# A graph network in three edge passes: a 26-step ring of gathers for pass three, and another order of matmuls in pass two

**Profile.** How to read it: one execution, slowest core, us unless ns; L and a number is a source line. 1 busy time by engine, 2 the same in 40 slices (tenths; PEclk the granted TensorE clock), 3 DMA queues, 4 the chain that set the end, 5 groups by cost and what they waited for, 6 DMA issues and landing times.

```text
span 1926.9 us, 32188 instructions
## 1 busy us (share of the span) xinstructions
PE 1681.3 (87%) x8504; PEld 1343.3 (70%) x8504; DVE 1551.2 (81%) x5686; ACT 1146.3 (59%) x2662; POOL 1149.5 (60%) x1214
## 2 busy tenths in 40 slices
PE   7997898999898898989888888888988888897886
PEld 4665777777777777777667666677777777676775
DVE  7788999999999999999888888888756555565664
ACT  5656888888888888888556555556632222222221
POOL 4004777777777777775344444443537777777773
PEclk9998999999999999999999999999999999999998
DMA  4236999999999999999899999999866666666663
GB/s 153 77 110 202 322 340 337 345 323 340 343 337 330 342 345 335 334 345 332 258 333 328 334 324 327 326 328 322 278 209 209 197 194 203 189 205 194 198 203 104
DMA packets 212888, 522.87 MB, mean 271 GB/s; under 512 B 40519, under 2 KB 41952, under 8 KB 212581
## 3 DMA queue, kind: packets, MB, share of 16 engines
q1 hardware_dynamic: 144309, 367.78, 56.2%
q0 software_dynamic: 53856, 127.06, 22.2%
q10 hardware_dynamic: 14544, 25.97, 4.2%
HBM read 290.08 MB, written 233.96 MB: 272 GB/s over the span
## 4 chain that ended last, share of the span: by engine, by line
PE 30%; POOL 8%; issue 7%; DMA 3%; DVE 3%; ACT 0%; DVEq 0%; SPq 0%; POOLq 0%; ACTq 0%
PE bank L1223 10%; PE pair L1239 8%; POOL out L618 4%; PE bank L1265 4%; PE bank L1212 3%; DMA out<-osb,idx_out 2%; PE bank L1268 2%; PE bank L1219 1%; POOL hd L553 1%; POOL vout L553 1%; DMA xin<-in_x 1%; POOL olo L553 1%; POOL msg L553 1%; PE bank L1253 1%; DVE osb L782 1%
## 5 line engine op out<-in xcount | busy, mean ns | idle before, releaser
L1223 PE MATMUL bank<-W,hT 128*128 128x256 f32 x3136 | 744.9, 381 | 0.0
L1223 PEld LDWEIGHTS bank<-W,hT 128*128 128x128 f32 x3136 | 598.6, 191 | 86.2
L553 POOL DMA_INDIRECT xe<-in_x,idx_ends_sb x396 | 376.3, 950 | 122.1 <-issue 116.4
L553 POOL DMA_INDIRECT msg<-states,idx_slots x254 | 242.2, 953 | 317.7 <-PE pair L1239 203.6
L1239 PE MATMUL pair<-msg,S 128*128 128x258 f32 x904 | 283.9, 396 | 58.5 <-issue 52.2
L553 POOL DMA_INDIRECT vv<-node_table,idx_tab x198 | 187.3, 946 | 206.4 <-DMA node_table<-tab 124.3
L674 DVE TENSOR_TENSOR osb<-bank,xin 128x512 f32<-128x512 f32 x392 | 269.3, 687 | 22.7 <-PE bank L1223 21.1
L686 DVE BATCH_NORM_STATS2 st<-xin 128x6 f32<-128x256 f32 x784 | 274.1, 412 | 12.3 <-DMA xin<-in_x 12.0
L1212 PE MATMUL bank<-ident,xn 128*128 128x128 f32 x1568 | 211.0, 278 | 76.6 <-ACT xn L1052 76.6
L1212 PEld LDWEIGHTS bank<-ident,xn 128*128 128x128 f32 x1568 | 174.3, 141 | 134.7 <-ACT xn L1052 127.4
L1036 ACT ACTIVATE msg<-pair 1x258 f32<-1x258 f32 x449 | 165.6, 369 | 160.1 <-PE pair L1239 147.0
(11 more groups left out here) (169 smaller groups left out, 2318.0 us busy)
## 6 DMA issues: line engine op xcount, KB each, us to landing
xin<-in_x SPq DMA_DIRECT2D x196, 512.0 KB, 6.2
out<-osb SPq DMA_DIRECT2D x196, 512.0 KB
states<-vout SPq DMA_DIRECT2D x198, 258.0 KB, 4.6
rows<-states SPq DMA_DIRECT2D x198, 258.0 KB, 3.7
states<-msg SPq DMA_DIRECT2D x99, 258.0 KB, 7.6
own_x<-xe ACTq DMA_DIRECT2D x99, 256.0 KB
xe<-own_x SPq DMA_DIRECT2D x99, 256.0 KB, 3.2
xe<-in_x,idx_ends_sb POOLq DMA_INDIRECT x396
```

The lines of the kernel that those rows point to most:

```text
L553: pool.indirect_dma_start(out=to, out_offset=None, in_=table, in_offset=bass.IndirectOffsetOnAxis(ap=index, axis=0), bounds_check=bound, o ...
L1223: last = t.matmul(mm[k][:, j * D:(j + 1) * D], hT[:, d % 2, k, o:o + P], W123[:, c, :], start=False, stop=j == 1 and c == DC - 1)
```

**Starting point.**

| what | value |
|---|---|
| median time of three runs | 1924.61 us |
| the profiled execution's own time, and its span | 1928.65 us, 1926.9 us |
| PE, DVE, ACT, POOL busy over the span | 87%, 81%, 59%, 60% |
| stretch 1000 to 1250 us (pass two among it): PE busy, DMA share | 218.64 us, 0.97 |
| stretch 1350 to 1400 us (late tiles): PE busy, DMA share, GB/s | 47.37 us, 0.89, 280 |
| stretch 1450 to 1600 us (pass three): PE busy, POOL busy, DMA share | 129.01 us, 114.64 us, 0.65 |
| mean of one gather and of one scatter on POOL from 1330 to 1910 us | about 970 ns, 1001 ns |

**Task.**

```python
h = relu(layernorm(x))                 # x: 100000 x 256
# three GCN layers without a nonlinearity between them, over 25000 edges sorted by dst, plus self loops:
#   h = segment_sum((h @ W)[src] * norm) + b      (W1, W2, W3 are 256 x 256)
x = x + gcn(gcn(gcn(h)))
h = relu(layernorm(x))
x = x + h @ Wm      # Wm is zero except where an edge has src < 256 and dst < 256
```

**Change tried.** The ring of pass three has 26 buffers instead of 15. The new buffers lie in tensors whose contents are no longer needed by then, for which several small tensors are joined; the first twelve buffers use semaphores of earlier passes. GpSimd issues 26 steps' gathers ahead of pass three. In the pass, the other 73 steps are no longer gathered one to a step: each of the first 95 scatters has zero or one step of gathers ahead of it, spread evenly. Ten late tiles instead of seven stand ahead of pass three, so pass two has 49 tiles in its 99 steps. On TensorE a tile's second product half is issued at the start of the next step that has a tile, or, if a step of pass two without a tile comes first, between the two sums of that step.

```diff
-LATE = 7
-DEEP = 15
+LATE = 10
+DEEP = 26
...
+        def gathers_ahead_of(t):
+
+            return DEEP if t == 0 else min(STEPS, DEEP + t * (STEPS - DEEP) // (STEPS - SLOTS) + 1)
...
                     elif e == 2 * STEPS:
 
-                        for ahead in range(e, e + DEEP):
-                            gather_states(ahead)
-                    elif e + DEEP - 1 < 3 * STEPS:
-                        gather_states(e + DEEP - 1)
+                        for ahead in range(DEEP):
+                            gather_states(e + ahead)
                 if edge_pass(es[4]) == 3:
...
+                    for ahead in range(gathers_ahead_of(t), gathers_ahead_of(t + 1)):
+                        gather_states(2 * STEPS + ahead)
 
                     pool.wait_ge(fin_ready, t + 1 + 4)
...
+            half_done = []
+
+            def second_half():
+
+                if half_done:
+                    dense(half_done.pop(), 1)
...
-                if is_dense(back(d, 2)):
-                    dense(d - 2, 1)
+                if d is not None:
+                    second_half()
                 if k2 == 3:
                     edge_transposes(e2)
                 if k1:
                     sums(e1, 0)
                 if is_dense(back(d, 1)):
                     dense(d - 1, 0)
+                    half_done.append(d - 1)
+                elif k1 == 2:
+                    second_half()
```

More of the change, by code:

```diff
@@ L85, in gnn @@
         iota = sb("iota", [P, HALF + 2], F16)
[L86 to L89, removed]
+        products = sb("products", [P, 6 * DC * D])
+        W1_, W2_, W3_, WT1_, WT2_, W23 = (products[:, k * DC * D:(k + 1) * DC * D].rearrange("p (c n) -> p c n", c=DC) for k in range(6))
+        W, WT = [W1_, W2_, W3_], [WT1_, WT2_]
         W123 = sb("W123", [P, DC, D])
@@ L99, in gnn @@
         dnat = sb("dnat", [P, HT], I32)
-        hilof = sb("hilof", [P, 2, HT])
         olo = sb("olo", [P, RING, 2 * P], F16)
@@ L118, in gnn @@
         Wm = W[0]
-        idx_ends_sb = sb("idx_ends_sb", [P, STEPS, 4], I32)
-        idx_tab = sb("idx_tab", [P, STEPS, 2], I32)
         idx_slots = sb("idx_slots", [P, STEPS, 2], I32)
@@ L126, in gnn @@
         prev_sb = sb("prev_sb", [P, STEPS, 2], I32)
+        tables = sb("tables", [P, 6 * STEPS + 3 * HT])
+        idx_ends_sb = tables[:, 0:4 * STEPS].bitcast(I32).rearrange("p (a k) -> p a k", k=4)
+        idx_tab = tables[:, 4 * STEPS:6 * STEPS].bitcast(I32).rearrange("p (a k) -> p a k", k=2)
+        hilof = tables[:, 6 * STEPS:6 * STEPS + 2 * HT].rearrange("p (k n) -> p k n", k=2)
+        below = tables[:, 6 * STEPS + 2 * HT:6 * STEPS + 3 * HT]
         col_sb = sb("col_sb", [P, TILES], I32)
@@ L170, in gnn @@
         t1 = rows[:, slot_rows:slot_rows + 4 * R].rearrange("p (s u r) -> p s u r", u=2, r=R)
+        vv_room = vv.rearrange("p e n -> p (e n)")[:, 0:STEPS * 14]
+        rep_room = rep.rearrange("p k s u -> p (k s u)")
         spare = olo.rearrange("p j n -> p (j n)").bitcast(F32)
@@ L210, in gnn @@
         v_ld = sems("v_ld", SLOTS)
-        deep_ld = sems("deep_ld", DEEP)
+        deep_ld = sems("deep_ld", DEEP - 3 * SLOTS)
         xd_ld = sems("xd_ld", SLOTS)
@@ L371, in gathered @@
             j -= 3 * SLOTS
-            return spare[:, 2 * R * j:2 * R * (j + 1)].rearrange("p (u r) -> p u r", u=2)
+            for room in (spare, products, vv_room, tables, hist, rep_room):
+                if j < room.shape[1] // (2 * R):
+                    break
+                j -= room.shape[1] // (2 * R)
+            return room[:, 2 * R * j:2 * R * (j + 1)].rearrange("p (u r) -> p u r", u=2)
         def gather_done(e):
@@ L376, in gather_done @@
                 return v_ld[e % SLOTS], 32 * uses(STEPS, e)
-            j = e - 2 * STEPS
-            return deep_ld[j % DEEP], 32 * (j // DEEP + 1)
+            j = (e - 2 * STEPS) % DEEP
+            p, turn = j % SLOTS, 32 * ((e - 2 * STEPS) // DEEP + 1)
+            if j < SLOTS:
+                return v_ld[p], 32 * all_uses(2, p) + turn
+            if j < 2 * SLOTS:
+                return tg_ld[p], 32 * all_uses(1, p) + turn
+            if j < 3 * SLOTS:
+                return xe_ld[p], 64 * all_uses(1, p) + turn
+            return deep_ld[j - 3 * SLOTS], turn
+        def gathers_ahead_of(t):
+            return DEEP if t == 0 else min(STEPS, DEEP + t * (STEPS - DEEP) // (STEPS - SLOTS) + 1)
         def uses(first, e):
```

**After the run.** Run time went down by 1.3%.

The changed kernel took 1902.1 us, median of three runs (1895.7 to 1902.31), where the kernel before took 1924.61: 22.5 us less. The ratio of the runs is 0.9865, with a 95% interval from 0.9828 to 0.9902, so it is faster, by 1.35%.

What follows compares the result with a forecast made beforehand. The prediction took pass three to be bound by GpSimd (POOL), not TensorE (PE), for most of its length. Scatters 38 us shorter and a net cost of 8 us gave 1924.6 - 38 + 8 = 1895 us, range 1876 to 1913.

Steps and rivals of the forecast that it cites:

- the stage of scatters: Pass three from first scatter on: 95 x 4.58 + 4 x 2.6 = 446 us, about 38 us less than before.
- the stage before at 492 us: Pass three before the change: about 80 steps at 5.18 us and 19 at 4.12 us, 492 us.
- a loss where GpSimd meets a step without gathers: Pass three after the change: some unsized loss where POOL waits in such a step, allowed for in the 38 us.
- the 38: Pass three: the scatters, with gathers spread over 95 of them, take about 38 us less than before.
- three more of them at 16 us: Ahead of pass three: three more tiles add 16 us, enough for POOL's extra 27 us with the 10 it idles.
- 9 us for three tiles fewer: Pass two: losing three tiles, at 8.06 us with a tileless step against 2.4 to 2.9 alone, gives back about 9 us.
- the zero for the order: Pass two: the reordered product half fills two PE gaps of some 0.75 us per pair; counted 0, plus or minus 5 us.
- the loop through ScalarE and VectorE: Pass two: row copy, normalising and statistics wait on one another, about 8 us whatever PE does.
- strongest way to a slower end: Later transposes delay ScalarE in pass two and gathers run into pass three, giving about 1935 us; slower had chance 0.06.
- two terms of 25 and 20 us: Slower end: ScalarE 0.5 us later per pair of pass two, 25 us; gathers running into pass three, another 20.

**Why the prediction was right, and where its terms were off.**

The prediction was 1895 us, from 1876 to 1913, faster; the kernel took 1902.1, 22.5 us less than before instead of 29.6.

**Main cause: in pass three GpSimd's indirect DMAs set the pace, and the change gives it fewer of them and keeps it busy to the end.** The prediction set the stage of scatters 38 us shorter; it became 36.2 us shorter (478.7 to 442.5 us). One indirect DMA takes GpSimd 1.295 us. Sixteen fewer within the stage give 20.7 us; the other 15.5 us were idleness of GpSimd, near the end, after the gathers had run out and TensorE's 4.12 us to a step held it back. Both halves of the change, the ring of 26 buffers and the spread of the gathers, are needed: with the 26 buffers but one step of gathers to each scatter the stage was only 9.4 us shorter, and the kernel, which has the costs of the change too, took 1927.7 us, ratio 0.9996 to the kernel before; with the gathers spread over a ring of 15, seven late tiles and the old order of matmuls, the stage was 8.2 us shorter and the kernel took 1910.5 us, ratio 0.9908. The prediction's lengths themselves were too long: it put the stage before at 492 us, where the trace has 478.7, since the scatters behind the last gather do not all go at TensorE's 4.12 us to a step: the first seven steps use up what TensorE is ahead, at about 2.6 us; and it expected a loss where GpSimd meets a step without gathers, where none is in the trace. These two errors went almost alike into both sides of the difference, so that the 38 came out so near is in part luck.

That time is GpSimd's own, and not the transfers': a record of a scatter lasts 0.97 to 1.13 us, while the chain of waits of after (start, duration, what) has its landing as a longer piece:

```profile
1666.70 2.47 DMA out<-osb,idx_out
```

The Trainium skill, Perfetto Trace Analysis, section "DMA Instruction — SWDGE (GPSIMD)", says that for such a DMA the profile's end "is when the last DSP finishes generating descriptors (T6), not when the DMA engines finish moving the data (T9)"; this trace agrees, with about 1 us against 2.47.

**The late tiles.** Late tiles are node tiles done after pass two's edges, while GpSimd gathers ahead for pass three. The prediction had three more of them at 16 us, and they cost 15.1 between the first gather ahead and the first row load of pass three (the load of the rows that its first step starts from). That they would be long enough for the extra gathers was right (the last was out at 1429.5, the first row load at 1430.3). Whether they were needed was not asked: with seven late tiles and everything else of the change the kernel took 1894.4 us, ratio 0.9827, since gathers that run on for some 15 us into pass three still come before the sums that need them, and only delay the first scatter by 3.2 us.

**Pass two.** The prediction took off 9 us for three tiles fewer, and nothing, plus or minus 5 us, for the new order, in which TensorE does a tile's second product half between the two sums of the next step without a tile. From first to last gather, pass two became only 1.4 us shorter. The step that failed is the zero for the order: it costs. With the old order put back and the rest of the change kept, pass two took 388.7 us against 395.0, and the kernel 1894.6 us, ratio 0.9834. The three tiles alone are therefore worth 396.3 - 388.7 = 7.6 us, near the 9, and the order takes 5 to 6 us back (5.0 also with 52 tiles in pass two: 401.3 us with the new order, 396.3 before). The prediction said that the loop through ScalarE and VectorE takes about 8 us whatever TensorE does, and that filling TensorE's gaps would thus bring nothing; the first half of that did not hold: a pair of steps, one with a tile and one without, went from 8.06 to 8.16 us. The moved half delays the second sum of the step without a tile. ScalarE's copy of that sum's last row stands ahead of its copies of the transposed tile and of the normalising in ScalarE's order, so they start later, and the tile step's second sum with them. The transposes come later with that sum too, and no run tells the two causes apart. The prediction's strongest way to a slower end named a delay of ScalarE by the later transposes, but with 0.5 us to a pair (and its two terms of 25 and 20 us on top of 1895 give 1940, not 1935).

**Not in the sum.** The time from the first row load of pass three to the first scatter fell from 21.1 to 14.4 us, since one step of gathers stands between the gathers ahead and the first scatter instead of four: 6.7 us gained that the prediction did not have. With the gathers spread but a ring of 15 it was 12.7 us, so the gain is the spread's. The stretch up to pass two was 2.2 us longer in this trace, and the time from the last scatter's start to the end 1.5 us longer; no run tells why.

**What to carry to other kernels.**

Where one engine issues two kinds of DMA and one kind can be done early, count its DMAs in the stage: the stage takes at least that count times the cost of one, and reaches it only if the work is spread so that the engine has some in every step. A deeper ring that is refilled one for one moves idle time to the end; let it drain evenly.

Before a gap on one engine is filled, look at which engine reads the result that the filler delays, and in what order that engine takes its work: the gap may be slack in a loop that another engine closes.

When a change has parts that pay and parts that cost, the stages of the two traces tell them apart where the total time, with an interval of half a per cent or more, does not.

**What the runs showed of the hardware that was not expected.**

Where GpSimd had no idleness, the length of the scatter stage followed from a count alone, from the first start to the last: 342 indirect DMAs took 442.5 us with the change, and 364 took 470.5 with the gathers spread over a ring of 15, that is 1.298 and 1.296 us to the next one, at DMA shares of 0.66 and 0.65 of the engines. Where the gathers had run out in the kernel with 26 buffers and one step of gathers to each scatter, fourteen scatters in a row took 16.62 us over 13, 1.28 us each. Only among gathers alone, ahead of pass three, was one cheaper: 63.73 us over 51, 1.25 us each, though the DMA engines were busier then (share 0.89).
